# Identities of the triangular inverses written by DMA instead of by DVE

**Profiler page.** How to read it: one execution, slowest core, us unless ns; L and a number is a source line. 1 busy time by engine, 2 the same in 40 slices (tenths; PEclk the granted TensorE clock), 3 DMA queues, 4 the chain that set the end, 5 groups by cost and what they waited for, 6 DMA issues and landing times.

```text
span 343.2 us, 6963 instructions; the slowest of 8 cores (339.3 to 343.2 us)
## 1 busy us (share of the span) xinstructions
PE 280.4 (82%) x2589; PEld 229.7 (67%) x2589; DVE 212.8 (62%) x468; ACT 187.2 (55%) x345; POOL 154.0 (45%) x176
## 2 busy tenths in 40 slices
PE   1576667988889898889899999988987744999994
PEld 0355444866666686778778787867775523899883
DVE  2057764569988489869967977987664213232901
ACT  2022867748677866776786688487575121123000
POOL 1010798698145887932974793652641210000000
PEclk9999996999999999999999999999999875599998
DMA  7765011493202422281062049011009750025000
GB/s 167 215 227 169 19 63 62 140 317 158 63 1 63 166 114 61 63 281 58 2 224 118 0 126 358 26 19 46 3 0 307 307 170 0 0 94 186 2 0 15
DMA packets 8697, 37.83 MB, mean 110 GB/s; under 512 B 2132, under 2 KB 3416, under 8 KB 7128
## 3 DMA queue, kind: packets, MB, share of 16 engines
q1 hardware_dynamic: 8664, 37.39, 32.5%
HBM read 37.20 MB, written 0.18 MB: 109 GB/s over the span
## 4 chain that ended last, share of the span: by engine, by line
PE 52%; POOL 12%; ACT 10%; issue 10%; DVE 9%; DMA 4%; SPq 2%; POOLq 1%; DVEq 0%; ACTq 0%
PE fill L522 12%; PE y_bank L733 6%; POOL ex L1271 4%; PE products L717 4%; DMA nw_sb<-normw 4%; PE products L692 4%; DVE sil L1018 2%; PE products L678 2%; PE products L669 2%; PE x_bank L575 2%; PE wt_bank L604 2%; PE products L564 2%; PE x_bank L597 2%; PE products L671 2%; POOL hz L1287 2%
## 5 line engine op out<-in xcount | busy, mean ns | idle before, releaser
L522 PE MATMUL fill<-xT,wt 128*128 128x256 f32 (+2 forms) x384 | 82.1, 357 | 10.1 <-DVE sil L1018 6.8
L522 PEld LDWEIGHTS fill<-xT,wt 128*128 128x128 f32 x384 | 62.6, 203 | 20.0 <-DVE sil L1018 9.4
L1018 DVE SCALAR_TENSOR_TENSOR sil<-fill,cw,sil 128x255 f32<-128x255 f32 (+1 forms) x144 | 59.4, 472 | 10.2 <-ACT sil L784 10.2
L1061 DVE CAST_PREDICATED t<-levm,x_bank 128x512 f16<-128x512 uint8 x48 | 34.0, 709 | 23.3 <-PE x_bank L597 19.5
L1271 POOL TENSOR_SCALAR ex<-grow,scal 128x128 f32<-128x128 f32 x64 | 46.6, 745 | 0.8 <-POOL at L1300 0.8
L1072 DVE CAST_PREDICATED u<-levm,wt_bank 128x512 f16<-128x512 uint8 x48 | 33.8, 704 | 0.0
L784 ACT ACTIVATE sil<-fill,cw 128x256 f32<-128x256 f32 x48 | 20.7, 472 | 20.0 <-PE fill L522 19.6
L880 ACT ACTIVATE x<-x_bank 128x512 f16<-128x512 f32 x40 | 23.9, 597 | 12.6 <-PE x_bank L575 12.3
L1307 POOL TENSOR_TENSOR qx<-cross,exb 128x512 f32<-128x512 f32 x16 | 20.5, 1284 | 13.8 <-PE products L671 9.8
L1257 POOL TENSOR_TENSOR nl<-nt,n 128x512 f16<-128x512 f32 x16 | 18.8, 1172 | 15.5 <-ACT n L868 15.5
L575 PEld LDWEIGHTS x_bank<-t,n 128*128 128x128 f16 x384 | 16.8, 99 | 12.6 <-DVE t L1061 8.3
(11 more groups left out here) (185 smaller groups left out, 622.0 us busy)
## 6 DMA issues: line engine op xcount, KB each, us to landing
wt<-wqkvz SPq DMA_DIRECT2D x7, 1536.0 KB, 9.6
w1s<-w SPq DMA_DIRECT2D x7, 768.0 KB, 10.4
wo<-wout SPq DMA_DIRECT2D x8, 512.0 KB, 6.8
grow<-rowsc SPq DMA_DIRECT2D x8, 512.0 KB, 5.0
wt<-w SPq DMA_DIRECT2D x1, 3072.0 KB, 14.8
wt<-wqkvz SPq DMA_DIRECT2D x2, 768.0 KB, 9.3
sil<-w SPq DMA_DIRECT2D x1, 1536.0 KB, 18.0
vtok<-w SPq DMA_DIRECT2D x1, 1024.0 KB, 4.9
```

The source lines that it names most:

```text
L522: mm = nc.tensor.matmul(dst[:, at_col:at_col + TOK - first], w[:, s, kt, c * HD:(c + 1) * HD], xT[:, kt, first:TOK], start=(kt == 0), stop ...
L1018: nc.vector.scalar_tensor_tensor(out=dst, in0=src, scalar=c, in1=dst, op0=ALU.mult, op1=ALU.add).then_inc(s_tap, 1)
L1061: nc.vector.copy_predicated(halves(t16[:, p % 2], n)[:, :, :, 0], by4(2 * n, n), packed(X_BANK, n)).then_inc(s_tup, 1)
```

**Starting point.**

| | before |
|---|---|
| time, median of 3 runs | 345.85 us (345.51 to 346.11) |
| profiled execution, span of the slowest core | 343.2 us (cores 339.3 to 343.2) |
| PE (matmul) busy | 280.4 us, 82% |
| DVE busy | 212.8 us, 62% |
| ACT busy | 187.2 us, 55% |
| POOL busy | 154.0 us, 45% |
| DMA, share of 16 engines | 32.5% (queue q1), 37.39 MB |
| chain that ended last | PE 52%, POOL 12%, ACT 10%, issue 10%, DVE 9%, DMA 4% |

**Reference program.**

```python
M = jnp.where(stril, jnp.einsum('bhncd,bhnmd->bhncm', k_beta, k) * decay, 0.0)
eye = jnp.eye(CHUNK, dtype=q.dtype)
T = jax.scipy.linalg.solve_triangular(eye + M, jnp.broadcast_to(eye, M.shape), lower=True)
v_c = jnp.einsum('bhnij,bhnjd->bhnid', T, v_beta)
k_cumdecay = jnp.einsum('bhnij,bhnjd->bhnid', T, k_beta * jnp.exp(g)[..., None])
...
x = x + _layernorm(_L0_attn_ref(_layernorm(x, axis=-1), ...), axis=-1)
x = x + _layernorm(_L0_ffn_ref(_layernorm(x, axis=-1), ...), axis=-1)
```

**Patch.** The copies of `eye` into `t16` and `u16` leave DVE's program. SyncE instead issues, at the same places of the order, two DMAs of 128 KB for each tile of each pair, from the constant `eye16` in DRAM (four identities of 128 columns each, 1 KB in each partition). They wait for the same semaphores as the copies did. The tiles' readiness is now counted by one semaphore for each slot, as DMAs add 16 each. DVE's first wait for the input constants (`s_small`) goes with the copies.

```diff
+        s_tu, s_ut = ([sem(f"{n}{i}") for i in range(2)] for n in ("s_tu", "s_ut"))
...
+            def start_inverse(p, which):
+
+                if which == 0:
+                    need(sp, s_xp, p - 2, 6, 6)
+                    need(sp, s_tup, p - 2, 6, 6)
+                    dst, ready = t16, s_tu
+                else:
+                    need(sp, s_y, p - 2, 4, 4)
+                    dst, ready = u16, s_ut
+                for b in range(2):
+                    sp.dma_start(dst[:, p % 2, 4 * b:4 * b + 4].rearrange("p m i -> p (m i)"),
+                                 eye16[:, 0:4].rearrange("p m i -> p (m i)")).then_inc(ready[p % 2], 16)
 
-            run({"weights": weights, "rows": rows, "owts": owts})
+            run({"weights": weights, "rows": rows, "owts": owts, "eye": start_inverse})
...
-            def start_inverse(p, which):
-
-                if p == 0:
-                    dve.wait_ge(s_small, 48)
-                whole = eye[:, 0:4].unsqueeze(1).to_broadcast([P, 2, 4, P])
-                if which == 0:
-                    need(dve, s_xp, p - 2, 6, 6)
-                    need(dve, s_tup, p - 2, 6, 6)
-                    nc.vector.tensor_copy(t16[:, p % 2].rearrange("p (b m) i -> p b m i", b=2), whole).then_inc(s_tu, 1)
-                else:
-                    need(dve, s_y, p - 2, 4, 4)
-                    nc.vector.tensor_copy(u16[:, p % 2].rearrange("p (b m) i -> p b m i", b=2), whole).then_inc(s_ut, 1)
...
             def t_(p, n):
                 need(dve, s_wlm, p, 6, n + 1)
                 if n == 0:
-                    need(dve, s_tu, p, 1, 1)
+                    dve.wait_ge(s_tu[p % 2], 32 * (p // 2) + 32)
...
             def u_(p, n):
                 if n == 0:
                     need(dve, s_wlm, p, 6, 1)
-                    need(dve, s_ut, p, 1, 1)
+                    dve.wait_ge(s_ut[p % 2], 32 * (p // 2) + 32)
...
             run({..., "t": t_, "u": u_, "rr": residual,
-                 "eye": start_inverse, "r1h": right_side, ...
+                 "r1h": right_side, ...
```

More of the change, by code:

```diff
@@ L289, in build @@
             sem, ("s_kk", "s_mask", "s_cross", "s_cap", "s_exp", "s_exb", "s_nt", "s_n16", "s_nl", "s_at", "s_qx"))
-        s_tu, s_ut, s_xp, s_xev, s_wlm, s_wtm, s_tup, s_uup = map(
-            sem, ("s_tu", "s_ut", "s_xp", "s_xev", "s_wlm", "s_wtm", "s_tup", "s_uup"))
+        s_xp, s_xev, s_wlm, s_wtm, s_tup, s_uup = map(
+            sem, ("s_xp", "s_xev", "s_wlm", "s_wtm", "s_tup", "s_uup"))
+        s_tu, s_ut = ([sem(f"{n}{i}") for i in range(2)] for n in ("s_tu", "s_ut"))
         s_y, s_y0, s_a, s_r, s_vn, s_v0s, s_p, s_r1h = map(
@@ L1118, in _ @@
             run({"gate": gate, "tap1": taps(1), "tap2": taps(2), "tap3": taps(3), "mask": mask, "nt": decayed, "t": t_, "u": u_, "rr": residual,
-                 "eye": start_inverse, "r1h": right_side, "hz": gated_outputs, "ht": normed_outputs, "acc": accumulate})
+                 "r1h": right_side, "hz": gated_outputs, "ht": normed_outputs, "acc": accumulate})
             ended = [0]
```

**Estimate beforehand.** DVE was taken to bound the start, with PE the busiest engine in the passes. From 345.85 us, 3.0 at the start and 1.3 in the passes were subtracted, giving 341.5 us, range 338.5 to 344.5.

**Outcome.** The kernel now needs 1.5% less time.

With the change the kernel takes 341.15 us (median of 4 runs, 340.57 to 341.32) against 345.98 us before (4 runs): 4.8 us less. The ratio of the runs is 0.9846, 95% interval 0.9817 to 0.9876; by the ratio the gain is 5.3 us (4.3 to 6.3). The profiled execution spans 339.5 us on its slowest core (cores 334.3 to 339.5), before 343.2; it is one of the timed ones, with 341.31 us, so a span is some 2 us shorter than the time of the same execution.

What follows compares the result with a forecast made beforehand.

Steps and rivals of the forecast that it cites:

- 3.0 us at the start: Start: without DVE's four identity copies ahead of the gates, 3.0 us of the 3.66 us was counted as kept.
- 1.3 us in the passes: Passes: six pairs' copies free 6.8 us of DVE time, most falling into idle time; a fifth, 1.3 us, counted as gain.
- The gates, 3.66 us earlier: Start: ACT's za was there at 18.81 us, DVE reached the gates at 22.47; without the copies they begin 3.66 us earlier.
- Not all of it is kept: Start: PE works on the second fill until 22.07 us, so only 3.0 of the 3.66 us was counted.
- The other side: SyncE's stream: waiting or late identity transfers delay later pairs' first masked copies about a microsecond, and weights; near 348 us; slower 0.07.

**Why the prediction came out, and which of its steps did not hold.**

The forecast was 341.5 us (338.5 to 344.5), from 3.0 us at the start and 1.3 us in the passes; the kernel took 341.15 us. That the sum came so close is in part luck: in the pair of profiles the stretch up to DVE's first masked copy, with which the passes over the eight head pairs begin, gave 4.1 us, and the passes from the first to the last masked copy nothing.

**The main cause** is the start. DVE runs its program in order, and four identity copies that are first used at some 50 us stood ahead of the gate arithmetic and behind a DMA that landed at 18 to 21 us, by the core. With every copy left on DVE and only these four moved to 6 to 9 us, into its idle time, the kernel took 342.64 us, where on the same chip the kernel before took 346.22 and the whole change 340.80: 3.6 of 5.4 us. On another chip the same kernel had gained less, 2.2 us by its ratio (0.9935, 0.9891 to 0.9980), so the size of this part is loose; in both traces the first masked copy came as early as with the whole change within some 0.6 us (48.3 and 47.7 us, where the whole change has 47.7 and 48.0 and the kernel before 51.8). With these four early on DVE and the rest by DMA it took 341.22 us, like the whole change. So that a DMA writes the first four shows as no part of the gain; that they left their place does.

**The gates, 3.66 us earlier: read on one core.** The mechanism was right, but the number came from the slowest core. Over the eight cores of the profile before, the first gate step followed the end of ACT's za, which it needs, by 21.51 - (18.74 + 0.22) = 2.55 us, and it moved by 2.6 us.

**"Not all of it is kept", since PE works on the second group of projection matmuls, the second fill, until 22.07 us: this step failed.** Nothing was lost there. The third fill, the next on the path, starts 4.89 us behind the first gate step before and 4.93 after (means of the cores). Instead PE gave something back: ACT's eviction of that fill starts 3.75 us behind the fill's start before and 2.09 us after. So in this pair the start is worth 4.1 us at the first masked copy (51.8 to 47.7 us), where 3.0 were counted: the term was mis-sized, in both directions, and the errors partly cancelled. Over all seven profiles of kernels with early gates it is 2.6 to 4.1 us, on the mean 3.6.

**Why the fill became shorter.** The same instructions follow each other every 0.43 us before (slowest core, from 27.36 us) and every 0.22 us after (from 24.67 us); the granted clock reads 1.00 in both stretches, so the profile's clock does not show why. What differs is the idle time: before, PE idled 2.04 us on the mean just ahead of the fill, waiting for DVE's taps (its convolution steps); after, 0.70 us. In the seven profiles with early gates the fill was slow again on eleven of 56 cores: on ten of them PE had idled 1.3 to 2.0 us ahead of it, on one hardly at all (0.01 us); on the other 45 it had idled at most 1.3 us. Idle time alone does not make a fill slow: in the kernel before, the sixteen instructions from 34.60 us ran in 3.72 us, fast, behind 1.70 us of it. So the idle time goes with the slow third fill, but what else decides is not shown, and the pair above, with none slow, is the luckiest of these profiles (evictions 2.30 to 2.69 us behind on the mean in the others). Three useless matmuls put into that idle time of the kernel before made it faster (ratio 0.9973, 0.9948 to 0.9997), with the eviction 2.51 us behind the fill's start instead of 3.75; the interval barely clears no gain. Eleven made the fill shorter still, 1.99 us, but started it 2.06 us later, and gained nothing.

**The passes, 1.3 us of 6.8 freed: the size fits, the proof is weak.** From the first to the last masked t copy six profiles with DVE's copies there have 206.0 us on the mean and five without 204.9: 1.1 us, though the first pair of profiles, before and after, has 205.4 in both. The times alone don't show it. DMA for pairs 2 to 7 alone gave a ratio of 0.9997 (0.9970 to 1.0023), so the gain there is at most 1.0 us by that run, and its medians are that 1.0 us apart (344.64 and 345.67); two kernels that differ in the passes alone stood 1.4 us apart with overlapping intervals. It lies between nothing and some 1.4 us. That most of the 6.8 us would become idle time held: from the first to the last masked copy DVE is busy 159.7 us before and 153.5 after (means of the cores), 6.2 us less, in stretches of the same length. Part of it shows in DVE's wait for PE's products ahead of the mask, 6.9 us before and 10.8 after on the mean of the cores. On the slowest core, before (us in total, times, longest):

```profile
DVE kqm L1026 <- PE products L567: 6.1, 9, 1.2
```

After:

```profile
DVE kqm L1040 <- PE products L581: 12.3, 9, 2.4
```

**The other side, transfers that come late and hold up SyncE's stream, did not happen.** SyncE does wait now, 32.0 us in all for the last corrections of the pairs on the slowest core, but no engine waits for an identity on any core. The last u transfers were issued at 233.15 us there and landed 2 us later, and the first masked copies of their pair ran at 241.62, waiting only for PE. PE's fills wait for weights 3.5 us on the mean of the cores, before and after. A kernel without any writing of the later identities (that part of the computation left out) took 342.29 us (ratio 0.9873, 0.9798 to 0.9947), no less than the kernels that wrote them, though with that interval a microsecond would not show.

**What to carry to other kernels.**

An instruction in an engine's ordered program costs what stands behind it, not its busy time: look for early instructions that wait for a late input and are used much later, and move them to where the engine idles, before moving the work to another engine. Read a gap at the start on all cores, as DMA landings differ from core to core (here the first gate step ran between 20.0 and 22.7 us). And when PE waits just ahead of a group of matmuls on the critical path, look at the length of the same group elsewhere: where the wait was shorter, the matmuls were often shorter too (here the eviction came 2.09 us behind the start of the group instead of 3.75).

**What the runs showed of the hardware.**

**The same fill instructions ran at two speeds.** Windows of the fills' instructions (stretch and its length, us; PE busy (instructions), PE weight load busy, granted clock, DMA share, GB/s) before; the second stretch holds the third fill and the start of the fourth:

```profile
18.30:22.10 3.80, 3.73 (x8) 2.51 (x8) 1.00 0.91 322
27.30:31.20 3.90, 3.84 (x10) 3.12 (x11) 1.00 0.40 83
34.50:38.40 3.90, 3.72 (x16) 2.96 (x16) 1.00 0.07 27
```

The third fill after, in the same columns:

```profile
24.60:26.70 2.10, 1.99 (x8) 1.44 (x8) 1.00 0.06 16
```

The 128x256 float32 instruction takes 3.73 / 8 = 0.47 us in the first stretch and 1.99 / 8 = 0.25 us in the last; the granted clock reads 1.00 in all four, so this column did not separate them, and the durations did. The third stretch, 3.72 / 16 = 0.23 us, is fast too. The Trainium skill's "TensorE: Matmul & The Clock Gate" (Part 1) says that the array runs at 1.2 GHz until activity releases its clock to 2.4; the two durations, 1.9 to 1, agree with it, though the granted clock of these rows does not show the lower level. Which speed a core met varied: with the same kernel (the whole change), eviction came 2.1 us behind the fill's start on all eight cores of one profiled execution and 3.6 to 3.8 us behind on two of eight of another.

**A DVE copy begun beside a POOL instruction took more than twice as long.** In the timeline before, at the start:

```profile
20.52 1.08 POOL L1235 CAST levm<-hz 128x768 uint8<-128x768 f32 x1 [18.73 <-DMA nw_sb<-normw]
20.83 1.05 DVE L1048 COPY u<-eye 128x1024 f16<-128x1024 f16 x1
...
22.13 0.41 DVE L1048 COPY u<-eye 128x1024 f16<-128x1024 f16 x1
```

The same copy takes 1.05 us beside POOL's cast and 0.41 us without, and the cast 1.08 us here and 0.82 us after the change, where no copy runs beside it. The t copy that had begun 0.03 us ahead of the cast took 0.43 us. The Trainium skill's "SBUF — State Buffer" (Who interferes with whom) names copies in DVE's two-port modes and POOL as the pair that block each other at a shared port; these rows agree, though they do not show the copy's mode. The long copy is part of the 1.98 us from the first of the four copies to the first gate step (20.49 to 22.47).
